# Reordered queues, a fourth early block and five PSUM banks for the last experts in a fused attention and experts kernel

**Trace summary.** The page is one execution under the profiler, slowest core; times in us unless marked ns, Lnnn a source line. Parts: engine busy times, 40 slices in busy tenths (PEclk is TensorE's granted clock), DMA queues, the critical chain, the costliest instruction groups (busy, mean ns, idle before and its releaser), DMA issues.

```text
span 324.8 us, 5373 instructions
## 1 busy us (share of the span) xinstructions
PE 294.5 (91%) x1831; PEld 197.0 (61%) x1831; DVE 248.4 (76%) x817; ACT 188.8 (58%) x443; POOL 81.1 (25%) x93
## 2 busy tenths in 40 slices
PE   8596878789989999999999999999999998999764
PEld 3375655356547757575857476687575755655653
DVE  7779876955898799579964987599958784947563
ACT  1545295466668474866687457834954865445330
POOL 8328320501330141223102510213222213103000
PEclk9879799999999999999999999999999999999999
DMA  5970000000000000000000000000000000000000
GB/s 158 240 145 2 0 2 1 2 1 2 1 1 4 0 4 0 17 4 0 3 1 3 0 18 3 1 18 1 1 3 16 3 0 20 1 18 2 0 16 16
DMA packets 12301, 5.92 MB, mean 18 GB/s; under 512 B 4081, under 2 KB 12082, under 8 KB 12274
## 3 DMA queue, kind: packets, MB, share of 16 engines
q1 hardware_dynamic: 11360, 4.59, 6.4%
q10 hardware_dynamic: 722, 0.72, 0.7%
q0 software_dynamic: 192, 0.27, 0.5%
HBM read 4.40 MB, written 1.05 MB: 17 GB/s over the span
## 4 chain that ended last, share of the span: by engine, by line
PE 57%; DVE 17%; issue 4%; ACT 3%; DMA 2%; POOL 1%; SPq 1%; DVEq 0%
PE pB L894 13%; PE wm L894 12%; PE pV L894 8%; PE wa L894 6%; DVE mx L1844 5%; PE wf L894 5%; PE wb L894 4%; DMA qT<-mT 2%; PE wa L1032 2%; PE pV L1105 2%; PE wb L1032 1%; PE wf L977 1%; DVE th L1922 1%; DVE hid L1934 1%; DVE th L1928 1%
## 5 line engine op out<-in xcount | busy, mean ns | idle before, releaser
L545 ACT ACTIVATE pT<-pB 128x1024 f32<-128x1024 f32 x48 | 49.5, 1030 | 25.8 <-PE pB L894 25.6
L331 POOL TENSOR_SCALAR_AFFINE_SELECT pT<-pT 128x1024 f32<-128x1024 f32 x32 | 35.5, 1110 | 115.6 <-ACT pT L545 115.6
L894 PE MATMUL pB<-qT,kT 64*128 64x512 f32 x192 | 54.2, 641 | 2.0 <-DMA qT<-mT 1.8
L1844 DVE TENSOR_REDUCE mx<-wa 128x2 f32<-128x512 f32 (+1 forms) x48 | 32.9, 686 | 8.2 <-PE wa L894 7.8
L894 PE MATMUL wm<-n3T,wgu 128*128 128x256 f32 x216 | 33.2, 291 | 2.4 <-DVE th L1928 2.1
L1844 DVE TENSOR_REDUCE mx<-wb 128x2 f32<-128x512 f32 (+1 forms) x48 | 32.5, 677 | 0.7 <-PE wb L894 0.7
L894 PEld LDWEIGHTS wm<-n3T,wgu 128*128 128x128 f32 x216 | 28.2, 188 | 5.7 <-DVE th L1928 3.9
L894 PE MATMUL wa<-kbd,qTr 128*128 128x256 f32 (+1 forms) x64 | 23.4, 406 | 4.5 <-DVE q L1832 2.4
L894 PEld LDWEIGHTS wa<-kbd,qTr 128*128 128x128 f32 x64 | 10.9, 188 | 21.9 <-DVE q L1832 8.5
L894 PE MATMUL pV<-pT,lat 128*32 128x512 f32 x192 | 23.9, 600 | 0.2 <-POOL pT L331 0.2
L894 PEld LDWEIGHTS pB<-qT,kT 64*128 64x128 f32 x192 | 14.4, 184 | 13.9 <-DMA qT<-mT 5.4
(11 more groups left out here) (257 smaller groups left out, 678.9 us busy)
## 6 DMA issues: line engine op xcount, KB each, us to landing
out<-x_all SPq DMA_DIRECT2D x8, 128.0 KB, 1.8
x_all<-in_x SPq DMA_DIRECT2D x1, 768.0 KB, 6.9
c_all<-in_ctx SPq DMA_DIRECT2D x1, 768.0 KB, 9.2
wq_raw<-in_L_ffn_Wq ACTq DMA_DIRECT2D x1, 512.0 KB, 4.3
qT<-mT SPq DMA_DIRECT2D x32, 4.0 KB
x_all<-in_x SPq DMA_DIRECT2D x2, 128.0 KB, 3.7
c_all<-in_ctx SPq DMA_DIRECT2D x2, 128.0 KB, 3.8
wo_g<-in_L_ffn_Wo SPq DMA_DIRECT2D x4, 64.0 KB, 5.0
```

Source lines behind the costliest of these rows:

```text
L331: pool.affine_select(out=part, in_=part, compare_op=ALU.is_ge, fill=0.0, base=0, pattern=[[0, 2 * NI], [1, P]], channel_multiplier=-1).the ...
L545: act.activation(pT[:, t + kt, 2 * g:2 * g + 2, :], pB[:].rearrange("p (h q) -> p h q", h=2), ACT.Exp).then_inc(s["exp_ready"], 1)
L894: return pe.matmul(out, lhsT, rhs, start=start, stop=stop)
L1844: V.tensor_reduce(mx[:, t, :, n * u:n * (u + 1)].rearrange("p e k -> p k e"), w[:].rearrange("p (k e q) -> p k e q", k=n, e=2), op=ALU.max ...
```

**Starting point.**

| what | value |
|---|---|
| time, median of 3 runs | 326.61 us (324.78 to 327.7) |
| profiled execution | 326.58 us, span 324.8 us |
| TensorE matmuls busy | 294.5 us, 91% of the span |
| VectorE busy | 248.4 us, 76% |
| ScalarE busy | 188.8 us, 58% |
| GpSimd busy | 81.1 us, 25% |
| mean granted TensorE clock | 0.983 of full speed |

**Computes.**

```python
x = x + tanh(g_xattn) * xattn(layernorm(x), ctx)
x = x + tanh(g_ffn) * ffn(layernorm(x))

# xattn(h, m): v = [rmsnorm(h), m]; one head of 128, causal over h, open over m
#   a = sigmoid(h @ gate_w.T + gate_b); (1 - a) * h + a * softmax(q k / sqrt(128)) @ v
# ffn(x):
x = x + attention(rmsnorm(x))        # 16 heads of 64, latent of 16, 32 rotated dims
xn = rmsnorm(x)
probs = softmax(xn @ Wgate + expert_bias)
topk_p, topk_i = top_k(probs, 2)     # normalised to a sum of 1
routed = einsum('ne,nec->nc', comb, experts(xn, Wg, Wu, Wd))
return x + shared(xn) + routed       # experts: (silu(x Wg) * (x Wu)) Wd
```

**Change tried.**

1. GpSimd: the three small gain loads are issued ahead of the clearing of kbd, and the first power (scale1(0)) comes ahead of the key loads and the clearing of bd and lat1. scale1(7) comes later, and the causal masks, norms and low parts are in another order.
2. TensorE has four extra lines of warm-up matmuls between batches 0 and 1 (7 matmuls of 128x512 bf16 that nothing reads), and x_gate comes ahead of the last transposition there.
3. Batch 3's cross-attention block uses wm0 and wm1, as batch 1's does; its steps and those of the later batches come earlier in the queues of all engines. The first experts wait until batch 3's block is done.
4. The last batch's gates use five banks (wm1, wa, wb, wf, wm0), its spread weights the two banks of pB, and its transposed weights and down product pV.
5. down is cut into two halves: experts 0 to 3 (hid 0 and 1) after the first weighing, experts 4 to 7 and the shared one after the second.
6. The queues of TensorE, VectorE, ScalarE, GpSimd and the row loads are reordered throughout.

```diff
-            return {0: (wf[:], pB[:, 0:512]), 1: (wm[0][:], wm[1][:])}.get(b, (wf[:], wf[:]))
+            return {0: (wf[:], pB[:, 0:512]), 1: (wm[0][:], wm[1][:]), 3: (wm[0][:], wm[1][:])}.get(b, (wf[:], wf[:]))
+
+        def one_bank(b):
+            return b not in (0, 1, 3)
+        def gate_bank(b, p):
+            return [wm[1], wa, wb, wf, wm[0]][p] if b == B - 1 else wm[(p + 1) % 2]
+
+        def spread_bank(b, a):
+            return pB[:, 512 * a:512 * (a + 1)] if b == B - 1 else wm[a][:]
+
+        def sum_bank(b):
+            return pV if b == B - 1 else wm[0]
...
 # GpSimd
+            load_gains()
+            kbd_zero()
             scale1(0)
+            load_keys()
+            mask_ranks()
+            zeros()
             scale1(1)
-            mask_ranks()
             scale1(2)
...
 # TensorE
             x_scores(1, 0)
             x_weightsT(1, 1)
+            keep_warm(4)
+            x_gate(1)
             x_weightsT(1, 0)
-            x_gate(1)
+            keep_warm(1)
             x_values(1)
             normed(0)
+            keep_warm(1)
             latent(0)
...
+            queries_(0, 1)
             latent(1)
-            queries_(0, 1)
-            keys(1)
             x_weightsT(2, 1)
+            pool_tokens(3)
             maxima(0, 0, 0)
             maxima(0, 0, 1)
             x_weightsT(2, 0)
+            x_queries(3)
             maxima(0, 0, 2)
+            x_gate(2)
+            keys(1)
             maxima(0, 0, 3)
-            x_gate(2)
+            x_scores(3, 1)
...
 # gate_up(b, p)
-                elif p == 1:
+                elif p == (NP if b == B - 1 else 1):
                     pe.wait_ge(s["logits_ready"], b + 1)
-                else:
+                elif b < B - 1:
                     pe.wait_ge(s["gu_read"], (NP + 1) * b + p - 1)
...
-            def down(b):
-                pe.wait_ge(s["hid_ready"], 2 * (b + 1))
-                w = wm[0]
-                for t in range(NT):
-                    for p in range(NP):
-                        mm(w[:, P * t:P * (t + 1)], hid[:, p, P * t:P * (t + 1)], wd[:, p, :], start=p == 0, stop=False)
-                    last = mm(w[:, P * t:P * (t + 1)], hid[:, NP, P * t:P * (t + 1)], swd[:], start=False)
-                last.then_inc(s["moe_psum"], 1)
+            def down(b, a):
+
+                pe.wait_ge(s["hid_ready"], 2 * b + a + 1)
+                if a == 1:
+                    pe.wait_ge(s["gu_read"], (NP + 1) * (b + 1))
+                w = sum_bank(b)
+                for p in [[0, 1], [NP, 2, 3]][a]:
+                    for t in range(NT):
+                        last = mm(w[:, P * t:P * (t + 1)], hid[:, p, P * t:P * (t + 1)], wd[:, p, :] if p < NP else swd[:],
+                                  start=p == 0 and t == 0, stop=p == 3 and t == 1)
+                if a == 1:
+                    last.then_inc(s["moe_psum"], 1)
```

More of the change, by code:

```diff
@@ L661, in _ @@
             minus_max(1, 1)
-            x_weights(4, 0)
-            gate(0, 0)
-            second_best(0)
+            x_weights(5, 0)
             queriesT(2, 0, 0)
@@ L667, in _ @@
             queriesT(2, 0, 1)
-            gate(0, 1)
[L669 to L674, removed]
+            x_weightsT(5, 1)
+            gate(0, 0)
+            second_best(0)
+            weights_(1, 1, 0, 0)
+            x_weightsT(5, 0)
+            nope(2, 1)
+            weights_(1, 1, 0, 1)
+            x_gate(5)
+            gate(0, 1)
             weights_(1, 1, 1, 0)
+            minus_max(2, 0)
@@ L701, in _ @@
[L701 to L707, removed]
-            second_best(1)
[L709 to L717, removed]
+            values(2, 0)
@@ L718, in _ @@
+            weights_(2, 1, 0, 0)
+            x_weights(6, 0)
+            nope(3, 1)
+            weights_(2, 1, 0, 1)
+            x_weightsT(6, 1)
+            weights_(2, 1, 1, 0)
+            valuesT(2, 0)
+            x_weightsT(6, 0)
+            minus_max(3, 0)
+            weights_(2, 1, 1, 1)
+            queriesT(3, 1, 0)
+            normed3(1)
+            queriesT(3, 1, 1)
+            weights_(3, 0, 0, 0)
+            x_gate(6)
+            second_best(1)
             nope(4, 0)
@@ L719, in _ @@
             values(2, 1)
-            normed(5)
             weights_(3, 0, 0, 1)
-            pool_tokens(6)
+            gate(1, 0)
+            valuesT(2, 1)
             gate(1, 1)
-            valuesT(2, 1)
-            x_queries(6)
             squares(2)
+            gate(1, 2)
             latent(4)
-            x_weights(6, 1)
             minus_max(3, 1)
-            gate(1, 2)
+            queriesT(4, 0, 0)
+            keys(4)
+            queriesT(4, 0, 1)
+            key_blocks(4)
@@ L731, in _ @@
             gate(1, 3)
[L732 to L735, removed]
+            weights_(3, 1, 0, 0)
+            nope(4, 1)
             values(3, 0)
-            weights_(3, 1, 0, 0)
+            normed(6)
+            weights_(3, 1, 0, 1)
             combT_(1)
[L739 to L742, removed]
+            gate(1, 4)
+            weights_(3, 1, 1, 0)
@@ L759, in _ @@
+            latent(5)
+            second_best(2)
+            gate(2, 0)
             x_queries(7)
-            squares(3)
+            gate(2, 1)
             minus_max(4, 1)
-            latent(5)
-            normed3(2)
             queriesT(5, 0, 0)
-            x_weights(7, 1)
[L766 to L772, removed]
+            keys(5)
+            queriesT(5, 0, 1)
@@ L773, in _ @@
+            gate(2, 2)
+            key_blocks(5)
+            weights_(4, 1, 0, 0)
+            gate(2, 3)
+            values(4, 0)
+            x_weights(7, 1)
             nope(5, 1)
-            gate(2, 1)
             weights_(4, 1, 0, 1)
+            weights_(4, 1, 1, 0)
             valuesT(4, 0)
-            weights_(4, 1, 1, 0)
+            gate(2, 4)
             x_weights(7, 0)
-            gate(2, 2)
+            combT_(2)
             weights_(4, 1, 1, 1)
             minus_max(5, 0)
-            gate(2, 3)
@@ L783, in _ @@
-            gate(2, 4)
             x_weightsT(7, 1)
             queriesT(5, 1, 0)
-            combT_(2)
             queriesT(5, 1, 1)
             values(4, 1)
-            x_weightsT(7, 0)
+            weights_(5, 0, 0, 0)
             nope(6, 0)
             valuesT(4, 1)
+            weights_(5, 0, 0, 1)
+            squares(4)
+            latent(6)
+            x_weightsT(7, 0)
+            keys(6)
+            key_blocks(6)
+            values(5, 0)
             x_gate(7)
+            minus_max(5, 1)
@@ L793, in _ @@
             normed3(3)
[L794 to L795 removed]
+            queriesT(6, 0, 0)
+            valuesT(5, 0)
+            queriesT(6, 0, 1)
+            second_best(3)
+            weights_(5, 1, 0, 0)
+            nope(6, 1)
+            weights_(5, 1, 0, 1)
             gate(3, 0)
[L797 to L798 removed]
+            weights_(5, 1, 1, 0)
+            normed(7)
             gate(3, 1)
[L800 to L801 removed]
+            weights_(5, 1, 1, 1)
@@ L802, in _ @@
             gate(3, 2)
-            queriesT(6, 0, 0)
-            queriesT(6, 0, 1)
+            minus_max(6, 0)
             gate(3, 3)
[L806 to L818, removed]
             queriesT(6, 1, 0)
@@ L820, in _ @@
             queriesT(6, 1, 1)
+            values(5, 1)
+            gate(3, 4)
             nope(7, 0)
-            values(5, 1)
-            normed3(4)
+            combT_(3)
             weights_(6, 0, 0, 0)
-            gate(4, 0)
             valuesT(5, 1)
-            second_best(4)
             weights_(6, 0, 0, 1)
             squares(5)
-            gate(4, 1)
+            normed3(4)
             latent(7)
             minus_max(6, 1)
+            second_best(4)
+            gate(4, 0)
@@ L833, in _ @@
+            queriesT(7, 0, 0)
+            queriesT(7, 0, 1)
+            gate(4, 1)
+            keys(7)
+            weights_(6, 1, 0, 0)
+            key_blocks(7)
+            nope(7, 1)
             gate(4, 2)
-            queriesT(7, 0, 0)
-            keys(7)
-            queriesT(7, 0, 1)
-            key_blocks(7)
             gate(4, 3)
-            weights_(6, 1, 0, 0)
-            nope(7, 1)
-            gate(4, 4)
             values(6, 0)
             weights_(6, 1, 0, 1)
+            gate(4, 4)
@@ L856, in _ @@
+            weights_(7, 0, 0, 0)
             gate(5, 1)
+            gate(5, 2)
+            valuesT(6, 1)
             weights_(7, 0, 0, 1)
-            gate(5, 2)
             gate(5, 3)
-            minus_max(7, 1)
             gate(5, 4)
-            combT_(5)
-            valuesT(6, 1)
             squares(6)
             weights_(7, 1, 0, 0)
+            combT_(5)
+            values(7, 0)
             weights_(7, 1, 0, 1)
-            values(7, 0)
+            weights_(7, 1, 1, 0)
             normed3(6)
-            weights_(7, 1, 1, 0)
+            valuesT(7, 0)
@@ L1470, in _ @@
             queriesT(5, 1, 1)
-            combT_(2)
             values(4, 1)
-            spread(2, 0)
```

(272 more changed lines are left out.)

815 lines of the change are left out of this document (378 added, 437 removed).

**Predicted.** TensorE was taken as the limit in the middle, so only idle time at either end could be won: 326.6 - 1.0 - 2.0 - 3.0 + 0.5 = 321.1 us, range 317.0 to 325.8 us.

**Effect.** The kernel now needs 1.2% less time.

The changed kernel takes 323.19 us (median of 20 runs, 321.54 to 326.04) beside 327.65 us for the kernel before (20 runs, 324.68 to 331.09). The ratio is 0.9877, with a 95% interval from 0.9852 to 0.9902, or 4.0 us of 327.65. Timed once more, beside the kernel before, the ratio was 0.9880 (0.9839 to 0.9922). Medians are of all runs and ratios come from the fast runs alone (those not over 1.5% above the fastest of their kernel), so a ratio isn't exactly the quotient of two medians.

The account below looks back on a forecast made before the run.

Parts of the forecast that it names:

- the start: Start of the kernel: GpSimd's first power begins 1.5 us earlier, of which 1.0 us was counted as won.
- the fill: Between 30 and 60 us: batch 3's first block moves about a block ahead into TensorE's idle time, 2.0 us won.
- the tail: Last batch: gate products, weights' transposition wait and 8 down matmuls leave the chain, 3.4 us, of which 3.0 us stay.
- new waits: Reordered middle of the kernel, between its two ends: 0.5 us added to the time.
- The failed step: First batches: VectorE waits for GpSimd's first power and TensorE for VectorE; with gate bias still to finish, 1.0 us won.
- The step in doubt: Between 30 and 60 us: of some 6 us of TensorE idle time, 2.0 us counted as won.
- The warm-up matmuls were to hold the clock: Early idle stretch: extra products that nothing reads fill TensorE's waits and should hold its clock; no separate size given.

**Why the prediction was right, and where its terms were off.**

The forecast was 321.1 us, between 317.0 and 325.8, from 326.6 us: 1.0 us won at the start, 2.0 us in the fill, 3.0 us in the tail, 0.5 us lost to new waits. The time came to 323.19 us from 327.65 us (ratio 0.9877, 4.0 us), inside the range and on the forecast side. The gain is about a quarter below the sum's 5.5 us. One term carries it: the other three were to bring 2.5 us together and brought 0.8 us, which can't be told from none. That the time is inside the range all the same is in part luck: the range (317.0 to 325.8 us) was wide enough for three terms that came to little.

- **The main cause is the tail.** The last batch's experts on five banks, and the down product started behind the first weighing, make the kernel 1.0% faster by themselves: put into the old kernel alone they gave 324.76 us beside 328.46 us (ratio 0.9900, 0.9855 to 0.9944, about 3.3 us), and the new kernel with the tail put back took 327.96 us (ratio 0.9975, 0.9946 to 1.0005). The forecast was 3.0 us, by reasoning that held: the second gate's products and the transposition of the weights left the chain of waits, VectorE's own gates became the limit, and behind the second weighing 12 down matmuls are left and 1.62 us, where there were 20 and 2.51 us (0.9 us saved, forecast 1.0). The traces show 2.4 us where the clock stayed full (14.0 us before, 11.7 us after).
- **Start: forecast 1.0 us won; it was not.** GpSimd's first power (the step of the norms that VectorE waits for) did start 1.2 us earlier, at 6.33 instead of 7.53 us. The failed step was that VectorE and TensorE would follow it with only the gate bias in the way. The reordering also moved batch 1's statistics ahead of batch 0's values on VectorE, where they stood 1.66 us for the second load of the tokens, and a copy that needs the constants ahead of the second power on GpSimd, where it stood 4.73 us. So TensorE's first transposition came at 11.57 instead of 10.33 us. With both calls moved back out of the way the kernel took 321.28 us beside 324.20 us for the changed one on the same chip (2.9 us by the medians, 2.3 us by the ratios, 0.9811 and 0.9880); with the statistics alone moved it took 325.92 us, ratio 0.9934, and was no faster than the changed kernel. The section "Tensor Engine Instruction (MATMUL, LD_WEIGHTS)" of the Trainium skill's page "Perfetto Trace Analysis" calls the execution queues of ScalarE, VectorE and GpSimd strictly first in, first out; by that rule such a wait holds up all behind it, and the trace agrees (1.66 and 4.73 us). Part of what came back may be the clock: with both calls moved TensorE's granted clock was 1.00 between 12 and 20 us, and 0.57 in the changed kernel; over whole runs its mean was 0.983 to 0.995, and 0.974 to 0.989 in the changed kernel beside it.
- **Fill: forecast 2.0 us for batch 3's early block, and start and fill together gave nothing.** With only the first 60 us of the change the kernel took 329.62 us, a ratio of 1.0030 (0.9999 to 1.0060). TensorE was busy 3.1 us more up to 60 us, of which 2.7 us were warm-up matmuls, and 2.3 us less from 60 to 100 us. The step in doubt is to count idle time filled as time won: work taken out of a later stretch leaves a gap there unless something else comes into its place. How much of the 2.0 us failed by that stays open, because this run also bears the start's loss. If the 2.9 us that moving the two calls gave could be had here as well, this kernel would be 1.9 us faster than the one before instead of 1.0 us slower, near the forecast; that is an estimate, and no such run was made.
- **Middle: forecast 0.5 us lost.** The later blocks, pulled ahead one place each, fill the hole that batch 3 left, and are worth some 1.8 us by the two ratios (0.9975 with all of the change but the tail, 1.0030 with its first 60 us alone; the intervals just overlap). There are new waits as well: one of 1.50 us for a row of maxima, between 100 and 140 us, where TensorE is busy 38.23 us (39.45 before).
- **The warm-up matmuls were to hold the clock.** That was not tested alone. The profiles of the changed kernel don't bear it out: in both the clock falls between 12 and 20 us (0.57 and 0.79; before 0.57), and once more, in one near 95 us, in the other near 38 us, where it also fell in the kernel before.

Taken together: with the two waits gone the kernel is 1.9% faster than before, 6.2 us. Less 3.3 us for the tail that leaves 2.9 us, beside the 2.5 us that the forecast had for start, fill and middle. So the forecast was nearer for the kernel without the two waits than for the one that was made.

Left open: what the early block is worth without the two waits at the start, whether the 11 warm-up matmuls do anything, and how much of the last 2.9 us is the clock.

**What to carry to other kernels.**

When an operation is moved ahead in one queue, follow its result through the queues of the engines that use it, and look for anything between that waits for a load: here two such waits ate a lead of 1.2 us, and 2.9 us more were to be had by moving two calls (the granted clock was higher as well then, so not all of it need be the waits). When later work fills an idle stretch, look at the stretch that it came from: here the first 60 us of the change alone won nothing. And take warm-up matmuls out of TensorE's busy time before you read it as work: they were 2.7 of 3.1 us here. At the end of a kernel banks that have fallen free are worth more than order: with five in place of two, and the last product begun with half of its inputs, the kernel got 3.3 us shorter.

**What the runs showed of the hardware.**

The granted TensorE clock falls to its lower level (1.2 of 2.4 GHz) for short stretches, but not at fixed places for one and the same kernel. Between 12 and 20 us it does so in every profile but that of the kernel with both waits gone. The changed kernel's first profile has it once more here:

```profile
92.00:94.00 2.00, 1.11 (x8) 0.71 (x8) 2.00 (x4) 0.69 (x4) 1.59 (x2) 0.99 0.01 4
94.00:98.00 4.00, 4.00 (x15) 2.94 (x14) 2.97 (x10) 1.80 (x5) 0.71 (x1) 0.58 0.02 4
```

and its second profile here:

```profile
33.00:36.00 3.00, 1.45 (x11) 0.87 (x9) 2.09 (x7) 0.19 (x1) 1.64 (x1) 1.00 0.00 0
36.00:40.00 4.00, 3.68 (x17) 3.22 (x18) 3.95 (x19) 1.77 (x6) 0.81 (x1) 0.72 0.00 0
```

In both TensorE had been about half busy just before (1.11 of 2 us, 1.45 of 3 us), and the dip falls on the work behind the gap, not on the gap. Such a stretch doesn't always bring one: between 32 and 36 us TensorE was busy 2.32 of 4 us in the first profile and 2.45 of 4 us in the second, and only in the second the clock fell behind it. The Trainium skill, page "TensorE: Matmul & The Clock Gate", section "What's actually happening", has the throttled clock as the default and activity as what lifts it; the trace agrees in so far as both dips follow a half idle stretch.

A dip also falls into the last stage in five of the eight profiles. In the kernel before the 20 matmuls of the last down product took 2.51 us at full clock. They took 3.84 us with the tail put back, and 4.13 us with the first 60 us of the change alone, at a granted clock of 0.69 and 0.60 between 320 and 323 us.

Within one kernel the slower runs are largely those with a lower mean clock. Of the changed kernel's 20 runs the four with a mean granted clock of 0.989 took 321.8 to 322.2 us, the eight with 0.979 took 323.1 to 325.0 us.

The loads at the start land at different times from run to run. The copy that waits for the constants started at 13.48 us in the changed kernel, at 14.17 us in its second profile, and at 15.34 us with the tail put back, though nothing was changed ahead of it. What stands behind such a load carries that spread into its start.
